# Second image's key-value sums in their own PSUM bank, two running sums, the head mask on GpSimd, the query fold ahead of the turning

### What is the reference?

```python
x = x + L0(_gn(x), conv weight, bias, meta_pe)        # circular depthwise convolution along one axis
x = x + L1(_gn(x), qkv_w, proj_w, ...)

def L1(x, ...):                                       # per image: L = 56*56 = 3136 tokens of C = 96
    xs = tokens of x
    xn = layernorm(xs) * ln_g + ln_b
    mid = silu(xn @ fc1_w + fc1_b) @ fc2_w + fc2_b
    q, k, v = heads of xs @ qkv_w                     # 8 heads of 12
    q = q / norm(q);  k = k / norm(k)
    attn = einsum('bhld,bhle->bhde', k, v)            # one 12x12 matrix per head, summed over all tokens of the image
    o = 0.5 * v + 1 / pi * einsum('bhld,bhde->bhle', q, attn)
    o = o / norm(o) + mid
    return o @ proj_w + proj_b
```

### What was edited?

A tile's second image gets its sum in `p_conv`, the bank of the convolution's late steps, as one more user in that bank's order (`SUMS_PLACE`; its place number ends in .5, so no `fill` runs it, and it only tells who uses the bank before and after). `a_acc` is doubled, one half for even and one for odd images, so that the first image's sum stays where it is while the second one's begins. The mask of the first three images moves from `accumulate` on DVE to `heads_of` on POOL, in slot n + 3 behind `token_rstd`; that of the last image stays on DVE (`last_heads`). `to_tokens` waits only for the first sum of a tile. `fold_queries` stands ahead of `to_channels`. In slots 2 to 9 `accumulate` stands ahead of `mix_sums` and the first root step. The `back` and `stats` steps of the fourth image (index 3) each come one place earlier.

```diff
-    (quads(["back"], 3), 44, 3),
-    (stats("mid", 3), 45, 3),
+    (quads(["back"], 3), 43, 3),
+    (stats("mid", 3), 44, 3),
...
+SUMS_PLACE = [(len(FILL_GAPS) * (n + LAG_A) + FILL_GAPS.index(7) + 0.5, ("sums", n)) for n in range(NT) if len(images_of(n)) > 1]
...
-        a_acc = sb("a_acc", [C, C])
+        a_acc = sb("a_acc", [C, 2, C])
...
+            if kind == "sums":
+                return s_acc, sums_before(step[1] + 1)
...
-                    wait(pe, s_acc, sums_before(n - LAG_A))
+
+                    in_slot_before = n - 1 - LAG_A
+                    wait(pe, s_acc, sums_before(in_slot_before) + (in_slot_before >= 0))
...
-                        wait(pe, s_acc, sums_before(n) + number)
+                        if number == 0:
+                            wait(pe, s_acc, sums_before(n))
+                            dst = p_a
+                        else:
+                            dst = bank_for(("sums", n))[0:C, 0:C]
...
-                            mm = pe.matmul(p_a, k_hat[low:high, C * k:C * k + C], kv[low:high, n % 2, k, C:2 * C],
+                            mm = pe.matmul(dst, k_hat[low:high, C * k:C * k + C], kv[low:high, n % 2, k, C:2 * C],
...
+                fold_queries(s - LAG_FOLD)
                 to_channels(s)
-                fold_queries(s - LAG_FOLD)
...
-                        if n == last_tile(i):
-                            dve.wait_ge(s_acc, number + 1)
-                            wait(dve, s_wqa_mm, i)
-                            dve.tensor_tensor(a_bd[:], a_acc[:], head_mask, ALU.mult).then_inc(s_abd, 1)
+                            dve.tensor_tensor(acc, src, acc, ALU.add).then_inc(s_acc, 1)
...
+                if not queried(s - 1):
+                    accumulate(s - LAG_A)
                 for n in queried(s):
                     mix_sums(n)
                 roots(s - LAG_QKV, (0,))
-                accumulate(s - LAG_A)
+                if queried(s - 1):
+                    accumulate(s - LAG_A)
...
+            def heads_of(n):
+
+                for i in ends(n):
+                    if i < B - 1:
+                        pool.wait_ge(s_acc, sums_before(n) + 1)
+                        wait(pool, s_wqa_mm, i)
+                        nc.gpsimd.tensor_tensor(a_bd[:], a_acc[:, i % 2, :], head_mask, ALU.mult).then_inc(s_abd, 1)
...
                 token_rstd(s)
+                heads_of(s - LAG_FOLD)
                 fill(0, 1, 2)
```

More of the change, by code:

```diff
@@ L275 @@
     (gn_steps("mid", 2), 40, 1),
-    (quads(["back"], 3), 44, 3),
-    (stats("mid", 3), 45, 3),
+    (quads(["back"], 3), 43, 3),
+    (stats("mid", 3), 44, 3),
     (gn_steps("mid", 3), 64, 1),
 ]
-PLACED = sorted(((first + every * i, step) for steps, first, every in PARTS for i, step in enumerate(steps)),
+SUMS_PLACE = [(len(FILL_GAPS) * (n + LAG_A) + FILL_GAPS.index(7) + 0.5, ("sums", n)) for n in range(NT) if len(images_of(n)) > 1]
+PLACED = sorted([(first + every * i, step) for steps, first, every in PARTS for i, step in enumerate(steps)] + SUMS_PLACE,
                 key=lambda x: x[0])
@@ L560, in build @@
         latest = {}
-        uses = [step for step in CONV_ORDER if step[0] in ("mean", "var", "fwd", "conv", "back")]
+        uses = [step for step in CONV_ORDER if step[0] in ("mean", "var", "fwd", "conv", "back", "sums")]
         for number, step in enumerate(uses):
@@ L1131, in accumulate, with last_heads @@
                 if due(n):
-                    for number, (i, _, _) in enumerate(images_of(n), start=sums_before(n)):
-                        dve.wait_ge(s_a, number + 1)
-                        wait(dve, s_acc, number)
+                    for number, (i, _, _) in enumerate(images_of(n)):
+                        dve.wait_ge(s_a, sums_before(n) + number + 1)
+                        wait(dve, s_acc, sums_before(n) + number)
+                        acc = a_acc[:, i % 2, :]
+                        src = bank_of["sums", n][0:C, 0:C] if number else p_a
                         if n == first_tile(i):
-                            wait(dve, s_abd, i)
-                            dve.tensor_copy(a_acc[:], p_a).then_inc(s_acc, 1)
-                        else:
-                            dve.tensor_tensor(a_acc[:], p_a, a_acc[:], ALU.add).then_inc(s_acc, 1)
-                        if n == last_tile(i):
-                            dve.wait_ge(s_acc, number + 1)
-                            wait(dve, s_wqa_mm, i)
-                            dve.tensor_tensor(a_bd[:], a_acc[:], head_mask, ALU.mult).then_inc(s_abd, 1)
+                            wait(dve, s_abd, i - 1)
+                            dve.tensor_copy(acc, src).then_inc(s_acc, 1)
+                        else:
+                            dve.tensor_tensor(acc, src, acc, ALU.add).then_inc(s_acc, 1)
+            def last_heads():
+                dve.wait_ge(s_acc, sums_before(NT))
+                dve.wait_ge(s_wqa_mm, B - 1)
+                dve.tensor_tensor(a_bd[:], a_acc[:, (B - 1) % 2, :], head_mask, ALU.mult).then_inc(s_abd, 1)
             def mix(n):
@@ L1244, in _ @@
             accumulate(last)
+            last_heads()
             mix_sums(qa_1)
```

### What does the profiler show before the change?

How to read it: one execution, slowest core, us unless ns; L and a number is a source line. 1 busy time by engine, 2 the same in 40 slices (tenths; PEclk the granted TensorE clock), 3 DMA queues, 4 the chain that set the end, 5 groups by cost and what they waited for, 6 DMA issues and landing times.

```text
span 368.5 us, 8019 instructions; the slowest of 8 cores (365.5 to 368.5 us)
## 1 busy us (share of the span) xinstructions
PE 336.2 (91%) x2689; PEld 264.3 (72%) x2689; DVE 291.1 (79%) x866; ACT 254.1 (69%) x549; POOL 239.8 (65%) x307
## 2 busy tenths in 40 slices
PE   7596998998998999989899997999999799998895
PEld 2463777885886777767788885888777578786752
DVE  6378477653689899998898898988788877879795
ACT  1278458634787888868888876788888588875342
POOL 9145123002278998887799977669988688897151
PEclk9758899999999999999999999999999999999999
DMA  7998300000000000000000000004000000400017
GB/s 197 224 172 182 87 2 3 2 4 2 2 1 3 0 3 1 2 0 0 4 0 3 0 3 1 2 0 133 0 3 1 3 0 0 133 1 2 0 41 222
DMA packets 3443, 13.22 MB, mean 36 GB/s; under 512 B 1244, under 2 KB 1948, under 8 KB 2716
## 3 DMA queue, kind: packets, MB, share of 16 engines
q1 hardware_dynamic: 3404, 12.72, 14.3%
HBM read 7.91 MB, written 4.82 MB: 35 GB/s over the span
## 4 chain that ended last, share of the span: by engine, by line
PE 59%; DVE 13%; POOL 10%; issue 8%; ACT 5%; DMA 2%; SPq 1%; DVEq 0%; POOLq 0%; ACTq 0%
PE p_ch L629 4%; PE p_out L846 4%; PE p_hid L748 3%; PE p_out L798 3%; PE p_hid L749 3%; PE p_hid L750 3%; PE p_out L750 3%; PE p_out L748 3%; PE p_out L749 3%; PE p_tok L770 3%; PE p_qkv L748 2%; PE p_root L702 2%; PE p_qkv L750 2%; PE p_qkv L749 2%; DMA b<-in_fc_b 2%
## 5 line engine op out<-in xcount | busy, mean ns | idle before, releaser
L518 POOL TENSOR_TENSOR hid_lo<-hid,hid_hi 128x512 fp32r<-128x512 f32 (+1 forms) x49 | 61.8, 1279 | 1.6 <-ACT hid_hi L1359 1.5
L1352 ACT ACTIVATE hid<-p_hid,b 128x512 f32<-128x512 f32 (+1 forms) x75 | 51.1, 682 | 16.8 <-PE p_hid L750 14.5
L1345 ACT ACTIVATE first<-p_qkv 128x192 f32<-128x192 f32 x98 | 32.1, 327 | 28.3 <-PE p_qkv L750 27.1
L1359 ACT CAST hid_hi<-hid 128x512 fp32r<-128x512 f32 (+1 forms) x75 | 46.4, 620 | 3.7 <-PE p_out L750 2.4
L1498 POOL TENSOR_TENSOR xn_lo<-xn,xn_hi 96x512 fp32r<-96x512 f32 (+1 forms) x25 | 31.3, 1254 | 20.0 <-ACT xn_hi L1329 19.7
L1489 POOL TENSOR_TENSOR ln_r<-ln_ve,pool_k 128x4 f32<-128x4 f32 (+1 forms) x25 | 24.9, 995 | 19.3 <-DVE ln_ve L1069 18.3
L748 PE MATMUL p_hid<-xn_lo,w_hi 128*128 128x512 f32 (+1 forms) x75 | 32.7, 436 | 0.0
L629 PE MATMUL p_ch<-idle 128*128 128x512 bf16 x89 | 30.3, 454 | 1.2 <-DVE idle L955 1.2
L748 PE MATMUL p_qkv<-w_qkv_lo,xn_hi 128*128 128x288 f32 x98 | 31.3, 319 | 0.1
L1085 DVE TENSOR_REDUCE ss<-first 128x32 f32<-128x384 f32 x49 | 26.8, 546 | 5.7 <-ACT first L1346 5.5
L1346 ACT COPY first<-p_qkv 128x192 f32<-128x192 f32 x98 | 31.1, 317 | 0.0
(11 more groups left out here) (214 smaller groups left out, 975.7 us busy)
## 6 DMA issues: line engine op xcount, KB each, us to landing
x<-in_x SPq DMA_DIRECT2D x3, 1176.0 KB, 20.3
shared<-in_circ SPq DMA_DIRECT2D x2, 1176.0 KB
out<-x SPq DMA_DIRECT2D x2, 1176.0 KB, 6.3
out<-x SPq DMA_DIRECT2D x1, 1104.0 KB, 4.8
x<-in_x SPq DMA_DIRECT2D x3, 336.0 KB, 4.4
out<-x SPq DMA_DIRECT2D x5, 192.0 KB, 3.3
hid<-in_fc_w SPq DMA_DIRECT2D x2, 144.0 KB, 5.4
const<-in_consts SPq DMA_DIRECT2D x1, 208.0 KB, 4.5
```

The source lines that it names most:

```text
L518: ops.tensor_tensor(hid_lo[:, m, w], hid[:, m, w], hid_hi[:, m, w].bitcast(F32), ALU.subtract).then_inc(s_hid_lo[m], 1)
L1345: nc.scalar.activation(sqr[:, k, :], src[0:TOK, 0:2 * C], ACT.Square, scale=ROOT_SCALE)
L1352: nc.scalar.activation(hid[:, m, 0:width(n)], p_hid[:, 0:width(n)], ACT.Silu, bias=b_1[:, m:m + 1]).then_inc(s_silu, 1)
L1359: nc.scalar.copy(hid_hi[:, m, 0:width(n)], hid[:, m, 0:width(n)]).then_inc(s_hid_hi, 1)
```

### How long did it take before?

| | us |
|---|---|
| median of 3 runs | 373.53 |
| the runs | 372.58, 373.53, 376.38 |
| the profiled execution | 371.01 |
| its span, slowest core (spans of the 8 cores) | 368.5 (365.5 to 368.5) |
| PE, DVE, ACT, POOL busy | 336.2, 291.1, 254.1, 239.8 |

### Faster or slower?

The kernel now needs 1.5% less time.

The changed kernel takes **366.2 us** (median of 4 runs, 365.07 to 369.37), against 366.5 predicted. The kernel before, run beside it, took 372.58, 373.53 and 376.38; a fourth execution, at 403.70, fell in the chip's slow state, and every time and ratio in this text is of fast executions alone. The ratio is 0.9846 with a 95% interval of 0.9802 to 0.9891: 1.5% faster. So the gain is 5.5 us, not 7.0. That the level came out right is luck: the three runs that the forecast started from (373.53) lay some 2 us high, and that made up for the gain that was missing.

A forecast was written before the change was run, and what follows sets the result against it. PE bounds the later slots, with three holes at two-image tiles; DVE nearly bounds slot 8. Terms 2.6 + 2.4 + 0.8 + 1.1 + 0.3 - 0.2 = 7.0 us, so 373.5 - 7.0 = 366.5 us, range 364.0 to 370.5.

The forecast's parts named there:

- Slot 20: Two-image slot without its PE hole: slot 19 plus one `attend` piece, 9.95 us instead of 12.56, gain 2.6 us.
- Slot 14: Two-image slot loses its hole, compared with slot 13 plus one 0.43 us quad: gain 2.4 us.
- Slot 8: Second image waits for DVE's addition emptying `p_conv`, about 1.1 us; slot 9 still begins earlier, gain 0.8 us.
- Slot 9: `accumulate` ahead of `mix_sums` lets `to_tokens` of slot 10 come sooner: gain 1.1 us, slot near 9.1.
- Slots 2 to 8, same reordering: The addition comes forward by one root step of about 0.2 us: gain 0.3 us, ends 0 and 0.6.
- The fold: Fold ahead of `to_channels` in slots 9, 15 and 21: gain 0, ends plus and minus 0.3 us per slot.
- The mask on POOL: Mask takes about 0.35 us on POOL, hidden by 1.7 us between `ln_sd` and PE's need: cost 0.
- Giving back: Slots 10 to 15, tight on DVE, may delay `xn_t` and `to_channels`: loss 0.2 us, bound 0 to 0.7.
- (a): Rival: DVE gives back 0.7 us in each of three or four slots; gain 4.5, time 369.0 us; chance 0.14.
- (b): Rival: bank wait also in slots 14 and 20, or blocked POOL mask stops PE; 368.6 to 370.5 us; chance 0.10.
- (c): Rival: slower, DVE bounds slots 10 to 15 with the moved quads; time 378.3 us; chance 0.03.
- (d): Rival: `to_tokens` still meets the second sum, half of slots 14 and 20 stays; time 369 us; chance 0.03.

The follow-up runs named there:

- the bank alone: Kernel before, with the second image's sum in `p_conv` and `to_tokens` waiting for the first sum only; mask on DVE, old order: 374.58 us, ratio 1.0092.
- the late order: Changed kernel with the addition put back behind the first root step in slots 2 to 8, ahead of `mix_sums` in slot 9 only: 365.14 us, ratio 0.9839.
- run 31: Not a label but a count: the kernel before, unchanged, run 31 more times in three sets, medians 371.34, 371.12 and 371.86 us.
- its nearest relatives: Changed kernel with only the fold put back behind `to_channels` (366.4 us), or only the fourth image's quads and statistics put back one place later (367.24 us).
- the mask alone: Kernel before, with `a_acc` doubled and the first three images' mask on POOL, both images still in `p_a`: 368.5 us, ratio 0.9942.

### Why was the prediction right, and where it failed?

**What bounds the kernel: right.** The three two-image holes were the thing to go for, and slots 14 and 20 became PE from end to end. The reading that the mask *waited* for POOL rather than worked is borne out: with the bank alone it again ends 0.11 us behind POOL's pair (228.35 and 228.24), and on POOL the same product takes 0.39 us. But the prediction priced PE's waits and never asked what DVE would do with the mask if only the wait were gone; had the diff held the bank alone, the same working would have forecast a gain where the chip lost 0.9%, and it had no term for the clock that a stop of 3.7 us takes with it.

**Slot 20: right**, 2.76 us against 2.6 (9.81 against the 9.95 worked out).

**Slot 14: right**, 2.89 us, of which 0.43 went with the quad: 2.46 against 2.4. That the shift of the quads "sums to nothing" holds for the moved work; the place that it takes the quad behind the sums away from is worth 1.2 us of wait (11.71 - 10.09 - 0.43), which the prediction named (the quad goes to fill(7)) without a price.

**Slot 8: the mechanism right, the size not.** The wait of the second image for DVE's addition is there, 1.08 us long ("about 1.1"). The gain was 0.49 instead of 0.8; with the late order it is 0.65, so 0.16 of the missing 0.3 is the reordering's.

**Slot 9: right**, 0.95 against 1.1, 9.19 against "near 9.1".

**Slots 2 to 8, same reordering: this step failed.** It forecast a gain of 0.3 us, with ends of 0 and 0.6; slots 0 to 7 lost 0.55. Its working moved the addition earlier by one root step and looked at nothing else that this moves on DVE. Its own sign of being wrong, a wait of `to_tokens` above 0.3 us, was there with 1.3 in slot 4. What did the damage is an operation that the prediction never names, the group norm's shift, which slid from a gap of POOL into the start of a POOL subtraction. The prediction had the rule in hand, and applied it to the mask alone: the Trainium skill ("SBUF — State Buffer", section "SBUF: two separate sides") has DVE with two SBUF inputs shut out for as long as a GpSimd operation holds the shared pair. The row of 2.13 us agrees and goes one further: the shift starts with the first POOL operation and ends with the second, 0.84 us later, so it was held over two in a row.

**The fold: right**, 0 with ends of 0.3; measured within 0.02.

**The mask on POOL: right.** It takes 0.39 us in each of its three places (0.35 forecast), and is done 1.1 to 1.6 us ahead of the fold; from the end of `ln_sd` to the fold there are 1.4 to 1.9 us, where 1.7 were read. Slot 9 of the kernel after:

```profile
168.61 0.39 POOL L1570 TENSOR_TENSOR a_bd<-a_acc,const 96x96 f32<-96x96 f32 x1
...
170.07 0.33 PE L789 MATMUL p_tok<-a_bd,w_qT 96*96 96x96 f32 x2
...
170.87 0.25 ACT L1393 COPY w_qa<-p_tok 96x96 f32<-96x96 f32 x1
171.17 1.13 PE L808 MATMUL p_out<-w_qa,xn 128*128 128x96 f32 x8 [0.33 <-ACT w_qa L1393]
```

**Giving back: the size near, the mechanism not seen.** 0.43 us went against 0.2, within the bound of 0.7. But the working had DVE late and `to_channels` waiting for `xn_t`, and in slots 10 to 14 of the kernel after PE waits for nobody (busy for 10.38 of 10.38 us in slot 11, where DVE has 10.10). 0.27 of it is there without the shifted quads, in slot 10, with PE busy for 10.30 of 10.31 us. What makes these slots longer stays open; that the number is near is luck.

**"The tail is unchanged": failed**, through the clock: 1.5 to 3.1 us on five of eight cores. The prediction's sum had no term for it: it compared work, and the work of the tail is indeed the same.

**The offset: failed.** The 2.5 us between the profiled execution and the median were taken as a property of the kernel. The changed kernel's medians stand 0.2 and 0.4 us above its first profiled execution (366.0), and the kernel before, run 31 times more, stands 0.1 to 0.9 above that execution. Three runs were too few to carry an offset of that size over.

Of the rivals, (a) did not come: 0.43 us went over slots 10 to 13, not 0.7 in three or four slots each, and PE waits nowhere for DVE there. (b) did not come: no bank wait in slots 14 and 20, and the mask on POOL is not blocked. But the kernel with the quads put back shows the bank wait in slot 14 at 1.2 us, so it is the shift of the quads that keeps (b) away. (c) and (d) are refuted by PE's 10.09 of 10.09 us in slot 14.

The accounts, in us: 2.76 + 2.46 + 0.49 + 0.95 from slots 20, 14, 8 and 9 make 6.66; 0.55 lost in slots 0 to 7, 0.43 in slots 10 to 13, and 0.03 between the rest leave 5.65 of slots; the tail, with the opening, takes back some 1.6 in the median span (366.95 - 5.65 would be 361.3; it is 362.95).

### What carries over to other kernels?

Where an operation is long because another engine holds it, price the operation as well as the wait it causes: the wait can be designed away and the time returns one slot later, as it did when the bank was changed without the mask (9.79 us in slot 20, 12.44 in slot 21). Read the granted clock beside every stop before the lost time is put down to it: of the 3.9 us that slots 14 and 15 lost with the bank alone, about 2.5 were the clock's. When work is put in another order on VectorE, list each of its short operations with two SBUF inputs and look what GpSimd runs at its new moment; 96 numbers can cost 2 us. Compare stretches over all cores rather than total times: here they showed 0.2 us where the runs' interval was 1 us and more.

### What did the runs show of the hardware?

- A VectorE operation with two SBUF inputs can be held over two GpSimd operations that follow each other without a gap: 2.13 us for 96x1 across 1.27 and 0.84 us in the changed kernel, 2.45 for 96x96 beside a pair of 2.48 with the bank alone. The same 96x1 operation takes 0.21 us when it starts first.
- The product of 96x96 takes 0.39 us on GpSimd, three times within 0.01, where VectorE, held by GpSimd, had needed 2.43. GpSimd was the faster place here, although an addition of that shape takes only 0.25 us on VectorE when nothing holds it.
- Around the end of a stop of PE of 3.7 us the granted clock fell to 1.2 GHz on all eight cores for part of slots 14 and 15; it cost 1.2 us in slot 14 (15.43 against 14.22 us with the same stop) and some 1.3 in slot 15 (12.3 to 12.5 against 11.1 to 11.2).
- Much shorter stops can do it too. With stops of 0.86 and 0.33 us and PE busy for 4.82 of 6 us in the tail, the clock fell on 22 of 32 cores in the changed kernel and its nearest relatives, on 6 of 16 with the bank or the mask alone, on 1 of 24 with the late order and on 0 of 8 before the change, at 1.4 to 3.1 us each time. 0.82 us of idle matmuls in the first stop kept it at full speed on all eight cores. What decides between these kernels is not shown.
